# Multiplies of resident constants in TensorE's gaps, in a one-core Macaron block

## The chip, the cores and the metric

The kernel runs on one core of one Trainium2 chip. The metric is the device time of one execution in microseconds (us). The engines are PE (TensorE; its weight loads are shown apart as PEld), DVE (VectorE), ACT (ScalarE), POOL (GpSimd) and the DMA queues (SPq, issued by SyncE). The profile also gives the granted clock of TensorE as a share of 2.4 GHz: 1.00 is 2.4 GHz, 0.50 is 1.2 GHz.

## The reference

The input x is (2, 2048, 256) float32, so 4096 tokens of 256 channels. Three steps run one after the other:

```python
x = x + 0.5 * ffn(layernorm(x), Ws, bs, W1, b1, W2, b2)
x = x + attention(layernorm(x), W_qkv, b_qkv, W_proj, b_proj)   # 16 heads of 16, causal, rotary
x = x + 0.5 * ffn(layernorm(x), Ws, bs, W1, b1, W2, b2)

def ffn(x, ...):                       # N = 4096 tokens, E = 8 experts, F = 1024, k = 512
    route_prob = softmax(xf @ Ws + bs).T
    route_vals, routes = top_k(route_prob, k)          # each expert takes its 512 best tokens
    h = gelu(einsum('ekd,edf->ekf', xf[routes], W1) + b1)
    out = (einsum('ekf,efd->ekd', h, W2) + b2) * route_vals[..., None]
    return zeros.at[routes].add(out)
```

The result must keep float32 accuracy.

## The kernel before

The kernel is one program: constants, an FFN, the attention, the FFN again. Each FFN is the function `ffn`; its work on the five engines is written out by hand, one instruction list for each engine, and semaphores order the lists. Nothing plans or reorders the work: PE does what its list says, in that list's order.

An FFN has these stages, seen from PE's list:

- The layernorm. Blocks of 512 tokens are turned on PE (`turn_block`, L554) and multiplied by the router's weights (`logits`, L564). The second FFN also projects the attention's output (L577).
- The logits are turned (L607), DVE and ACT form the softmax, and PE turns the probabilities so that 128 partitions hold them by expert (L613).
- The bisection finds, for all eight experts together, the 512th largest probability. It has `DIGITS` = 15 steps. In each, DVE counts the probabilities above three candidates (L766, three instructions with their accumulator reads), PE sums the counts over partitions with one small f32 matmul, `same` x `cnt` with three columns (L619, into bank 1), and DVE takes a digit from the sums and forms the next candidates (L781, L783, L785). DVE waits for PE and PE for DVE in every step.
- The thresholds are turned (L622). PE forms each selected token's rank with bf16 matmuls (L629 to L638), ACT copying the totals between them.
- The compaction of an expert (`compact`, L648): DVE builds a one-hot table in two halves (L824), PE multiplies it with the token numbers and values, 32 matmuls into bank 2. DVE copies the sum out (L831), PE spreads it with the f32 matmul `slot_values` (L655), DVE reads gate and index (L837, L838), and POOL gathers the expert's 512 rows by indirect DMA (L427). Experts 0 and 1 are compacted ahead of the expert loop, the others inside it.
- `turn_gathered` (L663) turns the gathered rows of an expert. ACT and DVE split them, and the weights, into an upper and a rest part, so that three fast matmuls stand for a precise one (`product`, L670 to L672).
- The expert loop: `up(e)` makes 8 blocks of the hidden layer into banks 3 to 5 in turn; then come the next expert's `turn_gathered` and a compaction; then `down(e)` with its output in banks 6 and 7.

PSUM has eight banks, `ps[0]` to `ps[7]`. Bank 5 holds a turned block in the layernorm stage and next a hidden block in the expert loop. Between the two it lies unused. `same` (128x128) is one of the constants, and `b2` (the experts' output biases, on all partitions) is loaded ahead of the layernorm and kept for the whole FFN; PE waits for it with `w_small`.

A f32 matmul with f32 operands is recorded in the trace as two weight loads and two matmuls. The turnings (transposes) are recorded as one of each.

Of the kernel before, what the change touches and what calls it, by code (L numbers as in the profile page):

```python
# [52 lines left out]
DIGITS = 15  # L53
# [42 lines left out]
class Core:  # L96
# [8 lines left out]
    def sb(self, name, shape, dt=F32, ctx=None):  # L105
        self.names += 1
        at = -(-self.nc.sbuf_base // ALIGN) * ALIGN
        t = (ctx or self.ctx).enter_context(self.nc.sbuf_tensor(f"{name}_{self.names}", shape, dt))
        self.offsets[t.name] = at
        return t  # L110
# [149 lines left out]
def ffn(core, ps, const, X, x_dram, y_dram, xn_dram, out_dram, w):  # L260
# [3 lines left out]
    ident, same, before, ones, iota, digit_marks, digits_i, earlier, mates, slot_map = (  # L264
        const[k] for k in ("ident", "same", "before", "ones", "iota", "digit_marks", "digits_i", "earlier", "mates",
                           "slot_map"))
# [12 lines left out]
        pe="b1_turned projected xn_turned xT_used lg_turned probs_turned total_ready t_turned totals_ready ranked "  # L279
# [7 lines left out]
    with ExitStack() as mem:  # L287
# [12 lines left out]
        b2 = sb("b2", [P, E, C])  # L300
# [53 lines left out]
        with nc.Block() as block:  # L354
# [187 lines left out]
            def _(pe):  # L542
# [15 lines left out]
                def logits(part):  # L558

                    pe.wait_ge(s["xT_copied"], START + KC * 2 * (part + 1))  # L560
                    for k in range(KC):
                        for blk in (2 * part, 2 * part + 1):
                            at = blk % 4 * TILE
                            m = pe.matmul(lgTp[blk // 4][at:at + TILE, :], ws[:, k, :], xT[:, blk % 4, k, :],  # L564
                                          start=(k == 0), stop=(k == KC - 1))
                            if k == KC - 1:
                                m.then_inc(s["xT_used"], 1)
# [33 lines left out]
                                     ).then_inc(s["b1_turned"], 1)  # L601
                logits(PARTS - 1)

                for g in range(2):
                    pe.wait_ge(s["lgT_copied"], START + g + 1)
                    for c in range(CPB):
                        m = pe.transpose(lgp[g][:, c * P:(c + 1) * P], lgT[:, g, c * P:(c + 1) * P], ident[:, :])  # L607
                    m.then_inc(s["lg_turned"], 1)
# [3 lines left out]
                for k in range(2):  # L612
                    m = pe.transpose(turn[0][:, k * P:(k + 1) * P],  # L613
                                     pr[:, :, :].rearrange("p c e -> p (c e)")[:, k * P:(k + 1) * P], ident[:, :])
                m.then_inc(s["probs_turned"], 1)

                for i in range(DIGITS):
                    pe.wait_ge(s["counted"], START + i + 1)
                    pe.matmul(turn[1][:, 0:3], same[:, :], cnt[:, :], start=True, stop=True  # L619
                              ).then_inc(s["total_ready"], 1)  # L620
                pe.wait_ge(s["t_spread"], START + 1)
                pe.transpose(turn[0][:, 0:P], spread[:, :], ident[:, :]).then_inc(s["t_turned"], 1)  # L622

# [2 lines left out]
                for n in range(4):  # L626
                    if n == 2:
                        pe.wait_ge(s["masks_ready"], START + 2)
                    m = pe.matmul(totalp[:, n * P:(n + 1) * P], members[:, n * P:(n + 1) * P], ones[:, :],  # L629
                                  start=True, stop=True)  # L630
# [3 lines left out]
                for n in range(4):  # L634
                    m = pe.matmul(rank[:, n * P:(n + 1) * P], totals[:, n, :], earlier[:, :], start=False,
                                  stop=False)
                    if n >= 2:
                        m = pe.matmul(rank[:, n * P:(n + 1) * P], totals[:, n - 2, :], mates[:, :], start=False,  # L638
                                      stop=(n == 3))
                m.then_inc(s["ranked"], 1)  # L640

                def compact(e):
                    pe.wait_ge(s["mv_ready"], START + e + 1)
                    pe.wait_ge(s["flat_ready"], START + e)
                    for c in range(NC):
                        if c % (NC // 2) == 0:
                            pe.wait_ge(s["onehot_ready"], START + 2 * e + c // (NC // 2) + 1)
                        m = pe.matmul(slots[0:SC * NV, P:2 * P], mv[:, e, c, :, :].rearrange("p a v -> p (a v)"),  # L648
                                      hot[:, e % 2, c, :], start=(c == 0), stop=(c == NC - 1))
                    m.then_inc(s["compacted"], 1)  # L650

                def slot_values(e):
                    pe.wait_ge(s["flat_ready"], START + e + 1)
                    pe.wait_ge(s["idx_ready"], START + e)
                    pe.matmul(slots[:, 0:2 * SC], flat[:, :], slot_map[:, :], start=True, stop=True  # L655
                              ).then_inc(s["slots_ready"], 1)

                def turn_gathered(e):
                    pe.wait_ge(gathered[e % 2], 16 * SC * (e // 2 + 1))
                    pe.wait_ge(s["xT_ready"], START + KC * e)  # L660
                    for k in range(KC):
                        for c in range(SC):
                            m = pe.transpose(turn[k][:, c * P:(c + 1) * P], xg[:, e % 2, c, k * P:(k + 1) * P],  # L663
                                             ident[:, :])
                    m.then_inc(s["xg_turned"], 1)
# [33 lines left out]
                        if c == 0 and e + 2 < E:  # L699
                            slot_values(e + 2)  # L700

                for e in range(2):
                    compact(e)
                    slot_values(e)
                turn_gathered(0)
                pe.wait_ge(s["places_read"], START + 2)
                for e in range(E):
                    up(e)
# [910 lines left out]
```

## Time and profile before

| | us |
|---|---|
| median of 3 runs | 1375.96 (1374.4 to 1378.04) |
| profiled execution | 1374.07 |
| its span, first to last instruction | 1372.4 |
| PE busy | 1128.8 (82%) |
| DVE busy | 722.7 (53%) |
| ACT busy | 892.1 (65%) |
| POOL busy | 368.3 (27%) |
| mean granted TensorE clock | 0.912 |

The profile is of one execution. Busy time is the time in which an engine had an instruction running. A matmul's record runs to its modelled end and overlaps with the next one's. The first FFN takes the first 325 us, the attention lies from there to about 1030 us, and the second FFN fills the rest. A row of a timeline gives start and duration in us, engine, source line, operation, output and inputs, and in square brackets how long the engine had been idle and what ended that.

### The profile page before, as it was taken

Reading aid. Unit: us, or ns where it says so; the run is one execution under the profiler, and the core shown is the slowest. Engines: PE = TensorE matmul, PEld = TensorE weight load, DVE = VectorE, ACT = ScalarE, POOL = GpSimd, SP = SyncE. Lnnn points to the kernel's source line nnn. Section 1 sums busy time; section 2 is a strip of 40 time slices with the busy share of each in tenths; the row PEclk is TensorE's granted clock in tenths of the full one; section 3 lists DMA queues with packets and bytes.
Section 4 is the critical chain, followed back from the end, with each engine's and each line's share of the span. In section 5 each row is a group of like instructions: output and inputs, shape, how many; then the busy total and the mean of one; then the engine's idle time right before and its main releaser. Section 6 shows DMA issues by size and latency. Waiting matters only on the chain. (4 is left out here: it accounts for less than half of the span.)

```text
span 1372.4 us, 20248 instructions
## 1 busy us (share of the span) xinstructions
PE 1128.8 (82%) x7616; PEld 673.1 (49%) x7616; DVE 722.7 (53%) x1350; ACT 892.1 (65%) x1206; POOL 368.3 (27%) x421
## 2 busy tenths in 40 slices
PE   2436999994679759999999999999958525999996
PEld 1225988983345423333333333333317414898895
DVE  5577777752578822344241414233316577777762
ACT  4504456451448669999999999999963411645642
POOL 0004566551100211213121212112100004456652
PEclk9757999997789969999999999999989756999998
DMA  6901355442534978162543526170006711445542
GB/s 232 306 0 59 96 139 126 105 77 61 160 139 170 191 205 188 31 83 37 74 61 50 77 33 88 22 100 15 9 18 215 247 59 31 113 103 139 127 81 24
DMA packets 87916, 140.34 MB, mean 102 GB/s; under 512 B 9224, under 2 KB 63464, under 8 KB 84456
## 3 DMA queue, kind: packets, MB, share of 16 engines
q1 hardware_dynamic: 74824, 119.02, 34.9%
q0 software_dynamic: 12992, 20.00, 8.4%
q8 instruction: 62, 1.02, 0.3%
q14 instruction: 38, 0.31, 0.1%
HBM read 92.52 MB, written 46.40 MB: 101 GB/s over the span
## 5 line engine op out<-in xcount | busy, mean ns | idle before, releaser
L1315 ACT ACTIVATE probs<-psum 128x1024 f32<-128x1024 f32 (+3 forms) x640 | 509.1, 1001 | 11.3 <-PE psum L1419 8.9
L1434 PE MATMUL psum<-probs,v_ones 128*32 128x512 f32 (+3 forms) x2560 | 301.1, 543 | 0.6 <-ACT probs L1315 0.6
L1419 PE MATMUL psum<-q_rows,k_rows 49*128 49x512 f32 (+3 forms) x1280 | 250.9, 447 | 14.0 <-ACT probs L1315 11.1
L1419 PEld LDWEIGHTS psum<-q_rows,k_rows 49*128 49x128 f32 x1280 | 115.2, 185 | 284.5 <-ACT probs L1315 266.2
L1225 POOL TENSOR_SCALAR_AFFINE_SELECT probs<-probs 128x256 f32<-128x256 f32 x256 | 103.3, 410 | 449.3 <-ACT probs L1315 445.8
L427 POOL DMA_INDIRECT xg<-xn_dram,idx x64 | 123.6, 1931 | 343.2 <-DVE idx L838 328.5
L503 ACT ACTIVATE hT<-psum,b1T 128x512 f32<-128x512 f32 x128 | 88.1, 689 | 159.6 <-PE psum L672 159.6
L1548 DVE LOAD_MASK_SELECT den<-psum x32 | 0.4, 14 | 360.3 <-PE psum L1434 337.9
L670 PE MATMUL psum<-weights_upper,hT_upper 128*128 128x256 f32 x512 | 146.9, 287 | 0.0
L672 PE MATMUL psum<-weights_upper,hT_rest 128*128 128x256 f32 x512 | 144.4, 282 | 0.0
L671 PE MATMUL psum<-weights_rest,hT_upper 128*128 128x256 f32 x512 | 144.0, 281 | 0.0
L848 DVE TENSOR_TENSOR hT_rest<-hT,hT_upper 128x512 fp32r<-128x512 f32 x128 | 86.0, 690 | 68.6 <-ACT hT_upper L498 67.5
L670 PE MATMUL psum<-xgT_upper,weights_upper 128*128 128x512 f32 x256 | 102.7, 401 | 6.8 <-DVE xgT_rest L843 6.8
L1550 DVE RECIPROCAL rec<-den 128x512 f32<-128x512 f32 x32 | 107.3, 3353 | 1.1
L672 PE MATMUL psum<-xgT_upper,weights_rest 128*128 128x512 f32 x256 | 102.4, 400 | 0.0
L671 PE MATMUL psum<-xgT_rest,weights_upper 128*128 128x512 f32 x256 | 102.3, 400 | 0.0
L670 PEld LDWEIGHTS psum<-weights_upper,hT_upper 128*128 128x128 f32 x512 | 96.5, 188 | 1.9 <-DVE hT_rest L848 0.4
L671 PEld LDWEIGHTS psum<-weights_rest,hT_upper 128*128 128x128 f32 x512 | 96.4, 188 | 0.1
L672 PEld LDWEIGHTS psum<-weights_upper,hT_rest 128*128 128x128 f32 x512 | 96.4, 188 | 0.0
L1434 PEld LDWEIGHTS psum<-probs,v_ones 128*32 128x32 f32 x2560 | 50.5, 108 | 72.0 <-issue 54.8
L1338 PE MATMUL psum<-xnT,wqk 128*128 128x512 f32 x128 | 64.3, 654 | 18.7 <-ACT qk_biased L1251 18.0
L498 ACT CAST hT_upper<-hT 128x512 fp32r<-128x512 f32 x128 | 76.5, 610 | 0.0
(179 smaller groups left out, 1479.7 us busy)
## 6 DMA issues: line engine op xcount, KB each, us to landing
weights<-in_L_ffn_W_dram SPq DMA_DIRECT2D x32, 1024.0 KB, 6.0
qk_dram<-qk_parts SPq DMA_DIRECT2D x16, 1024.0 KB, 6.4
q_rows<-qk_dram SPq DMA_DIRECT2D x42, 256.0 KB
k_rows<-qk_dram SPq DMA_DIRECT2D x42, 256.0 KB
xn_dram<-weights SPq DMA_DIRECT2D x8, 1024.0 KB, 4.6
X<-in_L_attn_x_dram SPq DMA_DIRECT2D x8, 512.0 KB, 7.6
x_dram<-X SPq DMA_DIRECT2D x1, 4096.0 KB, 17.2
X<-x_dram SPq DMA_DIRECT2D x8, 512.0 KB, 8.3
```

The costliest lines, as they stand in the source:

```text
L427: pool.indirect_dma_start(out=xg[:, e % 2, k, :], out_offset=None, in_=xn_dram, in_offset=bass.IndirectOffsetOnAxis(ap=idx[:, e % NIDX, k: ...
L498: act.copy(h_upper[:, f, :], hT[:, f, :]).then_inc(s["h_hi"], 1)
L503: act.activation(hT[:, f, :], hps[f % 3][:, :], ACT.Gelu_apprx_tanh, bias=b1T[:, e, f:f + 1]).then_inc(s["h_done"], 1)
L670: pe.matmul(out, a[0], b[0], start=first, stop=False)
L671: pe.matmul(out, a[0], b[1], start=False, stop=False)
L672: return pe.matmul(out, a[1], b[0], start=False, stop=last)
L848: dve.tensor_tensor(h_rest[:, f, :], hT[:, f, :], h_upper[:, f, :].bitcast(F32), ALU.subtract).then_inc(s["h_split"], 1)
L1225: pool.affine_select(blk, blk, [[0, 2], [1, P]], ALU.is_ge, 0.0, base=0, channel_multiplier=-1).then_inc(s["masked"], 1)
L1315: act.activation(pr_[:, n % RING_P, :, c0:BLK], src[:, n % RING_S, :, c0:BLK], ACT.Exp, scale=SCALE).then_inc(s["expd"], 1)
L1419: m = pe.matmul(ps[2 * (n % RING_S) + tl][:, c0:BLK], kr[rows, g % 2, pr, kt * P:(kt + 1) * P], qr[rows, g % 2, pr, q * BLK + c0:(q + 1) * ...
L1434: m = pe.matmul(ps[6 + blk % 2][32 * j:32 * j + 32, c0:BLK], va[:, b * TC + kt, (h0 + j) * VW:(h0 + j) * VW + 32], pr_[:, (n + j // 2) % R ...
L1550: dve.reciprocal(rec[:, r, :], den[:, r, :]).then_inc(s["rec_ready"], 1)
```

## The change

A helper `keep_clock(n)` is added to PE's list in `ffn`. It issues n f32 matmuls of the constant `same` with 512 columns of `b2` into bank 5. They signal no semaphore and wait for none, and their result is read by nothing. The helper is called at five kinds of place: behind the turning of the probabilities (1), behind the count matmul of each bisection step but the last (1 each, 14 in all), behind the ranking (2), behind the first expert's slot multiply (3), and behind the turning of the first gathered rows (2). The loop over the first two experts is written out for that; its order stays. DVE, ACT, POOL and SP keep their lists. Both FFNs get the change.

```diff
+                spare = b2[:, 0:2, :].rearrange("p e c -> p (e c)")
+
+                def keep_clock(n):
+
+                    for _ in range(n):
+                        pe.matmul(ps[5][:, :], same[:, :], spare, start=True, stop=True)
+
...
                 m.then_inc(s["probs_turned"], 1)
+                keep_clock(1)
 
                 for i in range(DIGITS):
                     pe.wait_ge(s["counted"], START + i + 1)
                     pe.matmul(turn[1][:, 0:3], same[:, :], cnt[:, :], start=True, stop=True
                               ).then_inc(s["total_ready"], 1)
+                    if i + 1 < DIGITS:
+                        keep_clock(1)
...
                 m.then_inc(s["ranked"], 1)
+                keep_clock(2)
...
-                for e in range(2):
-                    compact(e)
-                    slot_values(e)
+                compact(0)
+                slot_values(0)
+                keep_clock(3)
+                compact(1)
+                slot_values(1)
                 turn_gathered(0)
+                keep_clock(2)
                 pe.wait_ge(s["places_read"], START + 2)
```

## Rows read from the trace of the kernel before

**Rows 1.** The page: PE's busy time, and the clock in 40 slices.

```profile
PE 1128.8 (82%) x7616; PEld 673.1 (49%) x7616; DVE 722.7 (53%) x1350; ACT 892.1 (65%) x1206; POOL 368.3 (27%) x421
...
PEclk9757999997789969999999999999989756999998
```

**Rows 2.** PE's waits in both expert loops: us in total, times, longest.

```profile
PE psum L670 <- DVE xgT_rest L843: 3.4, 1, 3.4
...
PE psum L670 <- DVE xgT_rest L843: 3.5, 1, 3.5
```

**Rows 3.** Stretches, first FFN: length, PE busy (records), clock, DMA share, GB/s.

```profile
48.90:92.00 43.10, 9.91 (x33) 0.50 0.45 152
92.00:96.00 4.00, 2.04 (x12) 0.50 0.00 0
...
100.00:103.50 3.50, 3.25 (x32) 0.50 0.00 0
103.50:106.90 3.40, 0.60 (x5) 1.00 0.00 0
...
110.30:113.70 3.40, 2.80 (x26) 0.50 0.14 39
113.70:117.10 3.40, 2.05 (x19) 0.99 0.16 43
117.10:119.90 2.80, 0.00 (x1) 0.51 0.16 47
119.90:123.95 4.05, 4.05 (x10) 0.50 0.11 32
123.95:128.00 4.05, 4.05 (x19) 1.00 0.22 65
```

**Rows 4.** Stretches of the second FFN, and one of the attention.

```profile
1086.50:1130.00 43.50, 9.99 (x34) 0.50 0.40 136
...
1157.40:1161.60 4.20, 4.13 (x10) 0.50 0.13 37
...
386.80:390.20 3.40, 1.89 (x5) 1.00 0.72 223
```

**Rows 5.** Timeline of the bisection's first two steps, PE and DVE.

```profile
52.30 0.59 PE L619 MATMUL psum<-cnt,consts 128*128 128x3 f32 x2 [1.94 <-DVE junk L766]
...
54.97 0.50 PEld L619 LDWEIGHTS psum<-cnt,consts 128*128 128x128 f32 x2 [2.17 <-DVE junk L766]
54.97 0.59 PE L619 MATMUL psum<-cnt,consts 128*128 128x3 f32 x2 [2.09 <-DVE junk L766]
55.60 0.16 DVE L781 SCALAR_TENSOR_TENSOR keep<-psum,consts 128x3 int32<-128x3 f32 x1 [0.60 <-PE psum L619]
```

**Rows 6.** Timeline of the attention's projection: the first at clock 0.50, the second at 1.00.

```profile
374.54 2.08 PE L1338 MATMUL psum<-xnT,wqk 128*128 128x512 f32 x2 [7.41 <-ACT qk_biased L1251]
...
363.53 3.60 PE L1338 MATMUL psum<-xnT,wqk 128*128 128x512 f32 x8
```

**Rows 7.** Timeline of PE from the first compaction to the expert loop.

```profile
99.79 1.87 PE L648 MATMUL psum<-hot,mv 128*20 128x128 bf16 x16 [4.73 <-DVE hot L824]
101.91 1.80 PE L648 MATMUL psum<-hot,mv 128*20 128x128 bf16 x16 [0.25 <-DVE hot L824]
...
110.66 1.87 PE L648 MATMUL psum<-hot,mv 128*20 128x128 bf16 x16 [6.18 <-DVE hot L824]
...
112.76 1.51 PE L648 MATMUL psum<-hot,mv 128*20 128x128 bf16 x16 [0.24 <-DVE hot L824]
...
119.90 0.77 PE L670 MATMUL psum<-xgT_upper,weights_upper 128*128 128x512 f32 x1 [3.39 <-DVE xgT_rest L843]
```

**Rows 8.** Timeline at clock 1.00: a slot multiply, and a compaction inside the loop.

```profile
104.08 0.39 PE L655 MATMUL psum<-consts,flat_slots 128*128 128x8 f32 x2 [0.37 <-DVE flat_slots L831]
...
133.98 1.95 PE L648 MATMUL psum<-hot,mv 128*20 128x128 bf16 x32
```

## The prediction

> **What bounds the kernel now.** I read the page first. PE is busy for 82% of the span and its granted clock row has dips, in slices 2, 3, 10, 12 and 33 to 35 above all, where PE's busy digits are low too [rows 1]. Then the waits of PE inside the two expert loops. From the first expert product (119.9 and 1157.5 us) to the end of each FFN, PE waits once only, ahead of its first matmul [rows 2]. So each expert loop is one unbroken train of matmuls, and a microsecond taken away ahead of it or out of it moves everything behind it, down to the last scatter. The attention between the two FFNs isn't touched. Third, the table of stretches ahead of the first loop: during the 43 us of the bisection the clock is at 0.50 (1.2 GHz) with PE busy for 9.91 us. It comes up only behind the first compaction's matmuls, falls in the empty stretch behind them, comes up again with the second compaction, falls once more, and the first 4.05 us of the expert loop run at 0.50 [rows 3]. The second FFN repeats it: 43.5 us of bisection at 0.50 and 4.20 us of the expert loop at 0.50 [rows 4].
>
> What sets the time ahead of the loop is DVE, not PE: the three counts of a bisection step, the one-hot tables, the splits. PE is on that path only with short pieces that DVE waits for. One step of the bisection is 2.67 us from one count matmul's start (L619) to the next: 0.59 us of PE and 2.09 us in which PE is idle and DVE works [rows 5].
>
> **The change part by part.** It removes nothing, waits for nothing new and signals nothing. It puts 22 multiplies of 128x128 by 128x512 f32 into bank 5 per FFN (1 + 14 + 2 + 3 + 2), 44 in all. The operands have lain in memory since before the logits, and bank 5 is read by nobody until the expert loop overwrites it. So the cost can only be PE's own queue: a multiply that isn't done when the next real matmul's operands are ready.
>
> Size of one multiply. The qkv projection has the same form; each is recorded as two matmuls. From idle at the half clock such a pair takes 2.08 us, first issue to last result; at the full clock eight records (four multiplies) take 3.60 us, 0.90 each [rows 6]. Behind another matmul at the half clock the array is held for a little under 2.08, since the last result's way out overlaps with what follows; estimate 1.7 to 2.08.
>
> Does it fit? (a) Behind the turned probabilities: gap 1.94 us in the trace [rows 5]; nothing lost, or 0.14 once at worst. (b) In the bisection, 14 per FFN: gap 2.09 against at most 2.08 [rows 5, 6]. It fits, by little, and at the full clock with more than 1 us to spare. (c) Two behind the ranking: at most 4.16 in a gap of 4.73. (d) Three behind the first slot multiply: at most 6.24 at the half clock in 6.18, but the clock is full there (1.00 from 103.5 on), so 2.7. (e) Two behind the turning of the first gathered rows: 1.8 at the full clock and at most 4.16 at the half, in 3.39 [rows 3, 7]. At worst 0.8 us late per FFN, in a case where the clock would come up earlier all the same. I put the cost of all edits at 0 and keep 0.14 + 0.8 per FFN, 1.9 us, as the other end. DVE's instructions stay as they are. It reads bank 1 while bank 5 is written.
>
> What the full clock is worth at each place, if it is there:
> (1) Start of the expert loop. 10 matmuls in 4.05 us at 0.50 against 19 in 4.05 us at 1.00 [rows 3]: 4.05 x (1 - 10/19) = 1.9 us, and 4.13 x (1 - 10/19) = 2.0 in the second FFN [rows 4]. Together 3.9 us, all on the path, since PE never waits again [rows 2]. What is next late is ScalarE's table load and first GELU; the product of a third block is what would wait for them, and three banks are between.
> (2) Compactions. The second half of the 32 matmuls is ahead of DVE's copy: 1.80 us in the first, 1.51 in the second (where the clock came up on the way) [rows 7], against 0.98 for 16 at the full clock, from 32 in 1.95 [rows 8]. 0.8 + 0.5 = 1.3 us per FFN, 2.7 in all.
> (3) Bisection. The count matmul takes 0.59 us at the half clock; the slot multiply L655, the same two weight loads with 8 columns for 3, takes 0.39 at the full one [rows 5, 8]. 0.20 us a step, DVE waiting in each: 15 steps, two FFNs, 6.0 us. The ranking and two transposes add perhaps 0.5.
> Everything: 3.9 + 2.7 + 6.5 = 13.1 us. The other end: nothing.
>
> By the Trainium skill (TensorE: Matmul & The Clock Gate, Single matmul latency) the fixed part of a matmul is about the same at both clocks, 183 and 166 ns; with three columns a step would then win only some 35 ns and (3) 1 us in place of 6. The trace disagrees as far as it can: 0.59 against 0.39 for a pair with its weight loads.
>
> Which parts come true? (1) most surely. The clock is at 1.00 while the gathered rows are turned (113.7 to 117.1) and falls in the empty 2.8 us behind them [rows 3]. With two multiplies right there PE works on to about 118.1, and the products come at 119.9. The stretch most like it is 386.8 to 390.2 in the attention: four records of this very form, PE busy 1.89 us with the rest empty, and the clock stayed at 1.00 over it [rows 4]. I take the whole 3.9. (2) Three multiplies at the full clock end at about 107.2, and the second compaction starts at 110.7, an empty stretch as long as the one in which the clock fell; the two behind the ranking end at about 98.5 with the compaction at 99.8. No row tells which of the two comes out at the full clock: I take half, 1.3 us. (3) The open one. The clock starts low, so the multiply must lift it. What lifted it in the rows was an unbroken train (32 compaction matmuls, expert products). In the bisection it would be pulses at the half clock with pauses, and once the clock is up each pulse takes half as long and the pauses double, so it may well fall back. I take 0.
> Sum: 3.9 + 1.3 = 5.2 us. Against the profiled execution (1374.07 us, of which the span is 1372.4) that gives 1368.9. That execution lies 1.9 us under the median of the three runs, 1375.96, and is the lowest of all four, so I forecast 1375.96 - 5.2 = 1370.8 us for the median.
>
> **The rivals.** (A) Forecast: loop start and half of the compactions, bisection at 0.50. 1370.8, own range 1368.5 to 1373.5.
> (B) The pulses lift the clock in the bisection too. For it: PE goes from 0.59 us to some 2.3 us busy out of 2.67, and the second compaction's stretch (2.80 busy in 3.40) ended with the clock up [rows 3]. Against: much of that is the count matmul's latency, with three columns. In and out of the full clock about half of the time: 5.2 + 3 = 8.2, 1367.8. Up throughout, 13.1: 1362.9.
> (C) The change doesn't do what it says: the last two multiplies don't hold the clock either. The product starts 1.8 us after they end, and with no train between the clock may drop just as now. Against it is the attention's stretch. Then at most the compactions' 1.3: 1374.7 to 1376.
> (D) Slower. At the half clock the multiply outlasts DVE's gap and each total comes late. For it: 2.08 against 2.09 [rows 5, 6], and the next count matmul's two weight loads, 0.50 us, now lie beneath its own matmuls and may have to wait for the multiply's end. 0.50 x 28 = 14 us lost with the loop start's gain kept: 1375.96 + 14 - 5.2 = 1384.8. It decides from 5.2 / 28 = 0.19 us a step. Against it: in every train of the trace the next weights are loaded beneath the running matmul, and 2.08 counts the last result's way out.
>
> **How the numbers follow.** A 0.52, B 0.28 (0.18 partly, 0.10 throughout), C 0.13, D 0.07. Two runs of this kernel can be told apart from about 0.3%, 4.1 us, on. A's 5.2 lies close to that bound: 0.37 of its 0.52 faster, 0.15 the same. B is faster but for 0.01, C the same, D slower. Faster 0.64, same 0.29, slower 0.07. The range goes from B up throughout (1363.5) to C (1375.3); D and a little of each end lie outside.
>
> **What would show it.** In the changed kernel's table of stretches: the first four microseconds of both expert loops at 1.00, with 17 or more matmuls; the loops' starts (119.9, 1157.5) at most 1 or 2 us earlier. A count matmul pair at 0.59 says that the bisection stayed at the half clock, at 0.39 that it came up (B). A step still at 2.67 us says that the multiply fits; 2.8 or more is D, and PE's wait ahead of L619 would be gone. PE waiting for nothing at L648 or L670 would be edits (c) to (e) overrunning. The forecast is wrong if the loops still begin at 0.50, or if the bisection's 43 us change by more than 1 us either way.

## The result: 0.34% faster, from the start of the two expert loops

| | us |
|---|---|
| before, median of 7 runs | 1375.96 |
| changed, median of 7 runs | 1371.50 (1369.61 to 1373.9) |
| ratio | 0.9966, 95% interval 0.9954 to 0.9978 |
| profiled execution of the changed kernel, its span | 1369.6 |

The change wins 4.5 us. 1370.8 was predicted. A second timing of both kernels gave 0.9964 (0.9951 to 0.9977).

The page of the changed kernel, PE's busy time and the clock in 40 slices, answers to [rows 1]:

```profile
PE 1198.5 (88%) x7704; PEld 688.4 (50%) x7704; DVE 722.7 (53%) x1350; ACT 891.5 (65%) x1206; POOL 365.9 (27%) x421
...
PEclk9759999997789969999999999999988857999998
```

PE is busy for 70 us more, of which nothing is useful work, and the span is shorter. The clock row has changed in four digits only: slice 4 rose from 7 to 9 (103 to 137 us, the first compactions and the first loop's start), slice 34 from 6 to 7 (the same place of the second FFN), slices 31 and 32 are one down and one up. The bisections' slices, 2, 3 and 33, are as low as before. The table of stretches shows it more sharply (columns as in [rows 3]; the last two rows are of the second FFN):

```profile
48.90:92.00 43.10, 38.06 (x63) 0.51 0.46 155
...
100.00:103.50 3.50, 2.11 (x32) 1.00 0.00 0
103.50:106.90 3.40, 3.06 (x8) 1.00 0.00 0
...
110.30:113.70 3.40, 2.40 (x29) 0.63 0.15 43
113.70:117.10 3.40, 3.03 (x17) 0.50 0.14 39
...
119.90:123.95 4.05, 3.82 (x17) 1.00 0.16 45
...
1087.40:1124.90 37.50, 34.32 (x56) 0.50 0.43 147
1155.90:1160.00 4.10, 4.10 (x18) 1.00 0.21 50
```

Beside [rows 3, 4]: PE's busy time in the first FFN's bisection went from 9.91 to 38.06 us of 43.1, and the clock stayed at the half level. Both expert loops now begin at 1.00. The timeline of PE around the bisection's second step and from the first compaction to the loop answers to [rows 5, 7]:

```profile
55.32 0.59 PE L627 MATMUL psum<-cnt,consts 128*128 128x3 f32 x2 [0.17 <-DVE junk L780]
...
55.77 2.06 PE L609 MATMUL psum<-b,consts 128*128 128x512 f32 x2
55.94 0.16 DVE L795 SCALAR_TENSOR_TENSOR keep<-psum,consts 128x3 int32<-128x3 f32 x1 [0.61 <-PE psum L627]
...
58.00 0.59 PE L627 MATMUL psum<-cnt,consts 128*128 128x3 f32 x2 [0.17 <-DVE junk L780]
...
95.25 3.06 PE L609 MATMUL psum<-b,consts 128*128 128x512 f32 x4
100.19 1.05 PE L659 MATMUL psum<-hot,mv 128*20 128x128 bf16 x16 [1.88 <-DVE hot L838]
102.30 1.06 PE L659 MATMUL psum<-hot,mv 128*20 128x128 bf16 x16 [1.06 <-DVE hot L838]
...
112.42 1.88 PE L659 MATMUL psum<-hot,mv 128*20 128x128 bf16 x16 [1.00 <-DVE hot L838]
115.11 1.95 PE L674 MATMUL psum<-consts,xg 128*128 128x128 f32 x8
116.85 2.45 PE L609 MATMUL psum<-b,consts 128*128 128x512 f32 x4
120.13 0.47 PE L681 MATMUL psum<-xgT_upper,weights_upper 128*128 128x512 f32 x1 [0.83 <-DVE xgT_rest L857]
```

L609 is the multiply. It starts 0.45 us behind the count matmul's start, beneath its end, and its record ends 0.17 us ahead of the next count matmul. The step is 2.68 us from start to start, as before. So the gap was just wide enough, and the count pair still takes 0.59. In the first FFN the clock was up in the first compaction (1.05 and 1.06 for 16 matmuls, against 1.87 and 1.80 in [rows 7]). It fell in the second compaction, so the turning of the gathered rows took 1.95 us, against 1.09 before, and part of what was won at the first compaction was given back. The two last multiplies then ran until the clock was up, ahead of the first product.

In the second FFN the product (L681) follows the multiplies with no idle time ahead of it. The prediction had named that as the sign of an overrun, so DVE's part (L857) has to be looked at:

```profile
1154.17 2.62 PE L609 MATMUL psum<-b,consts 128*128 128x512 f32 x4
...
1155.08 1.29 DVE L857 TENSOR_TENSOR xgT_rest<-psum,xgT_upper 128x512 fp32r<-128x512 f32 x2
...
1156.62 0.47 PE L681 MATMUL psum<-xgT_upper,weights_upper 128*128 128x512 f32 x1
```

DVE ends at 1156.37 and the product begins 0.25 us later. In the kernel before that lag is 0.26 us in both FFNs. So the multiplies filled the gap to its end and held nothing back.

Cutting both executions at the same instructions gives the account. Each number is the difference of two starts in the trace (the last of the expert loop is the end of its last product), first FFN / second FFN, in us:

| stage | before | changed | a second profile of it |
|---|---|---|---|
| turned probabilities to first count matmul | 2.63 / 2.63 | 2.63 / 2.38 | 2.37 / 2.38 |
| first to last count matmul | 37.72 / 37.72 | 37.76 / 37.75 | 37.76 / 37.77 |
| last count matmul to first compaction | 9.78 / 9.78 | 9.80 / 9.78 | 9.78 / 9.78 |
| first compaction to first product | 20.10 / 20.48 | 19.94 / 20.29 | 19.93 / 20.82 |
| expert loop | 202.81 / 202.85 | 200.84 / 200.84 | 200.86 / 200.83 |

The loops give 1.97 + 2.01 = 3.98 us, the compactions 0.35, the rest of the touched stages 0.2: 4.5 us, the difference of the medians. That the two agree so closely is partly chance: the 0.2 ahead of the first count comes in e2 too, which has no multiplies there (2.37 us in both FFNs), and the second profile of the changed kernel gives 4.2 us by the same cuts, with the compactions 0.17 slower than before. The two profiled spans differ by only 2.8, because the stages that the change does not touch (layernorms, attention) took about 1.7 us longer in the changed kernel's profile.

### The profile page after: what moved, and what is told of

The parts are those of the page before. It is cut to its first block and busy times, and to the rows that moved or that the text cites. A ratio compares the mean times of both kernels' runs of the same rounds, so it can differ in the third digit from the quotient of the medians.

```text
span 1369.6 us, 20424 instructions
## 1 busy us (share of the span) xinstructions
PE 1198.5 (88%) x7704; PEld 688.4 (50%) x7704; DVE 722.7 (53%) x1350; ACT 891.5 (65%) x1206; POOL 365.9 (27%) x421
## 5 line engine op out<-in xcount | busy, mean ns | idle before, releaser
L681 PE MATMUL psum<-weights_upper,hT_upper 128*128 128x256 f32 x512 | 147.1, 287 | 0.0
L681 PE MATMUL psum<-xgT_upper,weights_upper 128*128 128x512 f32 x256 | 101.1, 395 | 0.8 <-DVE xgT_rest L857 0.8
L681 PEld LDWEIGHTS psum<-weights_upper,hT_upper 128*128 128x128 f32 x512 | 96.5, 188 | 1.9 <-DVE hT_rest L862 0.4
L609 PE MATMUL psum<-b,consts 128*128 128x512 f32 x88 | 80.3, 1030 | 0.0
```

The costliest lines, as they stand in the source:

```text
L609: pe.matmul(ps[5][:, :], same[:, :], spare, start=True, stop=True)
L681: pe.matmul(out, a[0], b[0], start=first, stop=False)
```

## The experiments

All ratios are against the kernel before on the same chip, in five rounds; the interval is the 95% one. The kernels ran on different chips, so their ratios can be compared better than their medians.

**Where the gain is: one group of multiplies at a time.** Four kernels, each the changed one with some calls left out:

```diff
 # e1_loop_only: 4 multiplies left
                 m.then_inc(s["probs_turned"], 1)
-                keep_clock(1)
...
-                    if i + 1 < DIGITS:
-                        keep_clock(1)
...
                 m.then_inc(s["ranked"], 1)
-                keep_clock(2)
...
                 slot_values(0)
-                keep_clock(3)
```
```diff
 # e2_no_bisection: 14 left
                 m.then_inc(s["probs_turned"], 1)
-                keep_clock(1)
...
-                    if i + 1 < DIGITS:
-                        keep_clock(1)
```
```diff
 # e3_bisection_only: 30 left
                 m.then_inc(s["ranked"], 1)
-                keep_clock(2)
...
                 slot_values(0)
-                keep_clock(3)
...
                 turn_gathered(0)
-                keep_clock(2)
```
```diff
 # e7_compactions_only: 10 left
                 m.then_inc(s["probs_turned"], 1)
-                keep_clock(1)
...
-                    if i + 1 < DIGITS:
-                        keep_clock(1)
...
                 turn_gathered(0)
-                keep_clock(2)
```

> Only the two multiplies behind the first turned rows are kept, 4 of the 44. Theory T (the gain is the expert loop's start at 2.4 GHz, and the bisection's multiplies bring nothing): both loops start at clock 1.00, saving 1.9 to 2.0 us each, 3.9 in all, so about 1372 us beside a kernel before at 1376; bisection and compactions as before. In this kernel the compactions have no multiplies, so a difference to the changed kernel (1371.5) of up to 1 us is theirs. Rival R1 (the gain comes from compactions and ranking, the loop start's clock is chance): 1375 or more here. Rival R2 (the multiplies do nothing, the difference is something like code layout): 1376.

> The changed kernel without the 15 multiplies behind the turned probabilities and in the bisection, so 7 of 22 per FFN remain. Theory T: the same time as the changed kernel, 1371.5 (1371 to 1372), with the count matmul pairs at 0.59 us in both. Rival R3 (the bisection's multiplies carry activity into the ranking and first compaction, whose second half took 1.06 us in place of 1.80): 1 to 2 us slower than the changed kernel. Rival R4 (the multiplies in the bisection cost something, being 0.2 us short of the gap): 0.5 us or more faster.

> Only the 15 multiplies per FFN behind the turned probabilities and in the bisection are kept. Theory T: 1376, no change, the clock at 0.50 over the bisection in both FFNs and both loops starting at 0.50. If the bisection's multiplies had a part in the gain (R3), 1374 to 1375.

> Only the two multiplies behind the ranking and the three behind the first slot multiply are kept, 10 of the 44. Theory T: the loops start at the half clock as before, the compactions win half of 2.7 us: 1.3 us, ratio 0.999, not to be told from no change. Rival R1 (these five carry the gain): ratio 0.9966 or under.

| kernel | multiplies | median us | before there, us | ratio (interval) | expert loops, us |
|---|---|---|---|---|---|
| only at the loop | 4 | 1372.76 | 1377.30 | 0.9959 (0.9947 to 0.9971) | 202.38 / 200.83 |
| all but the bisection's | 14 | 1372.36 | 1377.30 | 0.9965 (0.9953 to 0.9978) | 200.89 / 200.84 |
| only the bisection's | 30 | 1376.01 | 1377.30 | 0.9993 (0.9981 to 1.0006) | 202.89 / 203.11 |
| only ranking and compactions | 10 | 1375.09 | 1376.15 | 0.9991 (0.9982 to 1.0001) | 202.28 / 202.88 |
| all (second timing) | 44 | 1372.12 | 1376.15 | 0.9964 (0.9951 to 0.9977) | 200.86 / 200.83 |

Within the intervals four multiplies carry the whole gain and the 30 of the bisection none of it: with those alone the time is that of before, and without them it is that of the change. R1 and R2 fall. R3 and R4 speak of 0.5 to 2 us, and two intervals of 1.8 us to either side can't shut them out by themselves; but the two ratios lie 0.0001 apart, the bisection's cut is 37.76 us with the multiplies and 37.70 without, and the clock in e3 shows nothing carried over. The stretches, as in [rows 3]: first the bisection of the kernel that has only its multiplies there, up to its turned rows, and its first loop's start; then the first loop's start of the kernel that has only the loop's.

```profile
49.70:114.60 64.90, 47.77 (x139) 0.50 0.31 103
120.30:124.40 4.10, 4.06 (x10) 0.50 0.21 61
```

```profile
120.30:124.40 4.10, 4.10 (x12) 0.65 0.21 63
```

47.77 us of work in 64.9 left the clock at 0.50. The second row is the miss among these: I had expected both loops at 1.00, and in this profile the first one got 0.65, its clock up when the products began and down for 3.4 us a little later. Its loop took 202.38 us. In the second FFN, with 1.76 us of nothing behind them, the clock stayed up. Two multiplies with 2.06 us of nothing behind them are not a sure hold. The timed runs of this kernel are no worse for it than the others, within an interval of 1.6 us to either side.

**Why the bisection stayed slow: heavier pulses.** Two kernels add to the bisection's multiply, and nothing else. First e4_heavier, then e5_two:

```diff
+                def keep_half(n):
+
+                    for _ in range(n):
+                        pe.matmul(ps[5][:, 0:256], same[:, :], spare[:, 0:256], start=True, stop=True)
+
...
                     if i + 1 < DIGITS:
                         keep_clock(1)
+                        keep_half(1)
```
```diff
                     if i + 1 < DIGITS:
-                        keep_clock(1)
+                        keep_clock(2)
```

> The changed kernel with a second, 256-column multiply behind the 512-column one in each bisection step but the last. At 1.2 GHz the two don't fit in DVE's gap: each step that runs at the half clock gets some 0.3 us longer. Theory T (the clock stayed down in the bisection because the pulses were too light with their pauses): the clock rises within one to three steps and stays up, the count pair takes 0.39 us, the step 2.48 in place of 2.68, so 12 steps x 0.20 less 0.6 = 1.8 to 2.4 us per FFN, about 4 us under the changed kernel: 1367.5. Rival R5 (f32 multiplies behind a small matmul don't lift the clock in a stage in which DVE works, whatever their number): clock 0.50, every step 0.3 us longer, 28 x 0.3 = 8 us slower: 1380.

> The changed kernel with two 512-column multiplies behind each count matmul but the last, in place of one. At the half clock two take 3.4 us against a gap of 2.1, at the full one 1.8. Theory T: the first one or two steps take some 3.8 us in place of 2.68, then the clock is up and stays up, steps of 2.48; gain over the changed kernel 13 x 0.20 - 1.5 = 1.1 us per FFN, about 1369 us. Rival D of the prediction, in its pure form (the overrun is paid in each step): 28 x 1.1 = 31 us slower than the changed kernel.

e4 gave 0.9947 (0.9926 to 0.9968), 1370.0 us, e5 0.9960 (0.9948 to 0.9972), 1371.5 us. The timeline of PE in e4's first steps, a stretch of its bisection, and PE's timeline in e5's first steps:

```profile
51.50 0.59 PE L632 MATMUL psum<-cnt,consts 128*128 128x3 f32 x2 [0.23 <-DVE junk L786]
51.95 2.06 PE L609 MATMUL psum<-b,consts 128*128 128x512 f32 x2
53.80 1.06 PE L614 MATMUL psum<-b,consts 128*128 128x256 f32 x2
54.65 0.43 PE L632 MATMUL psum<-cnt,consts 128*128 128x3 f32 x2
...
57.16 0.39 PE L632 MATMUL psum<-cnt,consts 128*128 128x3 f32 x2 [0.37 <-DVE junk L786]
...
59.63 0.39 PE L632 MATMUL psum<-cnt,consts 128*128 128x3 f32 x2 [0.69 <-DVE junk L786]
```

```profile
55.60:89.70 34.10, 23.28 (x79) 1.00 0.34 123
```

```profile
51.45 0.58 PE L627 MATMUL psum<-cnt,consts 128*128 128x3 f32 x2 [0.32 <-DVE junk L780]
51.90 3.76 PE L609 MATMUL psum<-b,consts 128*128 128x512 f32 x4
55.45 0.43 PE L627 MATMUL psum<-cnt,consts 128*128 128x3 f32 x2
...
57.96 0.38 PE L627 MATMUL psum<-cnt,consts 128*128 128x3 f32 x2
```

L614 is the multiply of 256 columns. The first step of e4 is 3.15 us long, of e5 4.00: the multiplies overrun DVE's gap and the total comes late, as rival D had it. In the second step the clock comes up, and from then on the pair takes 0.39 us and the step 2.47. So the overrun is paid once, and R5 and D's pure form (31 us) fall. First to last count matmul takes 35.72 us in e4 in both FFNs (2.0 saved in each) and 36.56 / 36.36 in e5.

Against the change that is 4.0 us saved in e4's trace, and the ratio moved by 0.0019, 2.6 us (the intervals overlap). Part went into the next stage: first compaction to first product took 20.45 / 21.19 us, against 19.94 / 20.29, with the clock at 0.50 at the start of the first compaction in both FFNs and of the second in one. Both kernels fell short of what I had expected of them, 1367.5 us for e4 and 1369 for e5. In e5 the bisection's saving came (1.2 / 1.4 us against the change), and the same next stage, 20.40 / 21.18 us, gave 1.3 us of it back; its median lies 0.6 us under that of the change on the same chip, which the intervals don't tell from nothing. That nothing between bisection and ranking holds the clock is my reading of it; the next kernel fills these gaps too, but with all others at once.

**Everything filled.** e6_dense is the change with every gap of the stage filled more closely, sized for a PE at the full clock; `keep_part(n)` is one multiply of n columns:

```diff
+                keep_clock(2)                      # behind the turned logits
                 ...
                 keep_clock(1)                      # behind the turned probabilities
+                keep_part(256)
                 for i in range(DIGITS):
                     ...
-                    if i + 1 < DIGITS:
-                        keep_clock(1)
+                    keep_clock(1)
+                    if i + 1 < DIGITS:
+                        keep_part(256)
                 ...
+                keep_part(128)                     # behind the turned thresholds
+                keep_part(64)                      # behind the first rank matmul
-                keep_clock(2)                      # behind the ranking
+                keep_clock(4)
+                keep_part(256)                     # between the halves of compactions 0 and 1
-                keep_clock(3)                      # behind slot_values(0)
+                keep_clock(6)
-                keep_clock(2)                      # behind turn_gathered(0)
+                keep_clock(3)
```

> All gaps of the stage filled for a PE at the full clock: two multiplies behind the turned logits, 512 + 256 columns in each bisection step, 512 behind the last, small ones (128 and 64 columns) behind the turned thresholds and the first rank matmul, four behind the ranking, 256 columns between the two halves of the first two compactions, six behind the first slot multiply, three behind the turned gathered rows. Theory T: clock at 1.00 from the logits to the end of each FFN; everything of the prediction's sum is earned, 3.9 (loop starts) + 2.7 (compactions) + 6.0 (bisection) + 0.5 = 13 us under the kernel before: ratio 0.9905, about 1363.5 us. Where the clock is down by chance at the start, one or two steps pay 0.3 us. Rival R6 (each added multiply delays what follows it by a few tens of ns, or slows DVE's PSUM reads): less than 8 us gained, with the clock at 1.00.

It took 1361.9 us, ratio 0.9887 (0.9872 to 0.9901). Its stretches: bisection, then to the first product, then the loop's start.

```profile
51.40:86.30 34.90, 24.96 (x85) 1.00 0.46 156
86.30:114.40 28.10, 21.96 (x125) 1.00 0.08 24
114.40:118.50 4.10, 4.08 (x18) 1.00 0.23 67
```

By size nearly all of the prediction's sum of 13.1 us is there, though not term by term: the compactions give 1.8 of 2.7. The bisection takes 35.00 us in each FFN (5.4 saved in all, 6.0 summed), the stretch to the compaction 9.11 (1.3 saved), compaction to product 18.91 / 19.92 (1.8), the loops 200.82 / 201.16 (3.7), and 0.5 ahead of the first count (e2, which has no multiplies there, shows the same 2.37 us in both FFNs, so these 0.5 may be no gain of the fillers). That is 12.7 us from these cuts, 14.2 by the medians. R6 falls: DVE's chain is no slower, with PE busy for 24.96 of 34.90 us beside it. In the second FFN the clock fell at 1144.24 us, in the turning of the gathered rows and just behind PE's wait for them, and the three last multiplies, then at the half clock, were late:

```profile
1143.83 1.62 PE L685 MATMUL psum<-consts,xg 128*128 128x128 f32 x8 [0.86 <-DMA xg<-xn_dram,idx]
1145.24 3.94 PE L609 MATMUL psum<-b,consts 128*128 128x512 f32 x6
...
1146.30 1.27 DVE L868 TENSOR_TENSOR xgT_rest<-psum,xgT_upper 128x512 fp32r<-128x512 f32 x2
...
1148.62 0.80 PE L692 MATMUL psum<-xgT_upper,weights_upper 128*128 128x512 f32 x1
```

DVE's part (L868) had ended at 1147.57, and the product came 1.05 us later, against 0.26 where nothing is late: 0.8 us lost. The next kernel fills that wait too:

```diff
                 slot_values(1)
+                keep_part(256)
                 turn_gathered(0)
```

> The dense version with one more multiply of 256 columns per FFN, in the wait for the gathered rows between the second expert's slot multiply and the first turning. In the dense version's second FFN the clock fell there and the three last multiplies, at the half clock, held the first product back. Theory T: the clock stays at 1.00 there, both loops take 200.8 us; 0.3 to 1 us under the dense version: ratio 0.988. Rival R8 (that fall was not from the empty wait): the same stretch at 0.50 in one of the two FFNs again and no gain.

It took 1361.44 us, 0.9889 (0.9871 to 0.9907). In its profile the clock was at 1.00 from the second bisection to the loop, and the second FFN's compaction to product took 19.12 us in place of 19.92. The loops took 200.93 / 200.96. The 0.8 us is in the profile, but the timed runs can't tell it from nothing. Nor is R8 ruled out: e6 had kept the full clock in its first FFN without that piece, so two FFNs of one profile may be chance. Both versions beat the changed kernel by 0.8%.

**One part of the dense version undone.** e9 takes the 256-column piece out of the bisection steps again and leaves all else of e6.

> The dense version with one part undone: each bisection step has the 512-column multiply alone again, as in the changed kernel, and enters the bisection at the full clock. Theory T: at the full clock one multiply leaves more than half of each step empty, so the clock falls in the first few steps and doesn't come back before the ranking: 2 x 2.4 to 2.7 us slower than the dense version, 1367 us, ratio 0.992 to 0.993, count pairs mostly at 0.59. Rival R7 (what kept the bisection down in the changed kernel was only that it began there at the half clock): the clock stays up, same time as the dense version, 0.9887.

It took 1372.35 us, 0.9968 (0.9958 to 0.9979): 10.5 us over the dense version (10.9 over e8 on the same chip), where 5 were expected. The stretches first: the bisection's start, then the rest of it.

```profile
52.00:57.00 5.00, 2.75 (x9) 1.00 1.01 308
57.00:87.00 30.00, 27.10 (x45) 0.53 0.35 124
```

The steps are 2.47, 2.47, 2.48, 2.63 and then 2.68 us: the clock began at 1.00, fell in the fourth step and didn't come back. R7 falls. The light multiply neither lifts the clock nor holds it. That accounts for 4.2 us of bisection. Another part is an overrun, at the last gap in the second FFN, PE and DVE:

```profile
1152.14 1.97 PE L683 MATMUL psum<-consts,xg 128*128 128x128 f32 x8 [1.81 <-DMA xg<-xn_dram,idx]
1153.90 4.80 PE L609 MATMUL psum<-b,consts 128*128 128x512 f32 x6
...
1154.81 1.29 DVE L866 TENSOR_TENSOR xgT_rest<-psum,xgT_upper 128x512 fp32r<-128x512 f32 x2 [1.03 <-ACT xgT_upper L522]
...
1158.14 0.80 PE L690 MATMUL psum<-xgT_upper,weights_upper 128*128 128x512 f32 x1
```

DVE's part ended at 1156.10 and the product began at 1158.14, 2.04 us later against 0.26 where nothing is late: 1.8 us lost behind three multiplies that had been sized for the full clock and ran at the half. In the first FFN the lag was 0.99, 0.7 lost. From the last count matmul to the compaction took 9.90 us against 9.11, twice, and the second FFN's compaction to product 22.08 against 19.92. With the bisection that is 8.7 of the 10.5 us (4.2 + 1.6 + 2.2, and 0.7 in the first FFN's compactions); the first loop took 0.5 more, and the rest lies in stages that the kernels share.

## Why the prediction was right, and where it was not, point by point

- **The bound.** Each expert loop is a train without a wait, so its start is worth its full price. Right: 3.9 us summed from the record counts, 3.98 measured between first and last product.
- **Cost of the multiplies, 0.** Right. The edge I had seen, 2.08 against 2.09 us, is real but was drawn too tight: the multiply starts beneath the count matmul and PE is still idle 0.17 us ahead of the next. The step grew by 0.003 us. The sign that the prediction named for an overrun, a product without idle time ahead of it, did appear, in the second FFN; it was no sign, for the product came 0.25 us behind DVE as before. Rival D's mechanism exists, at its place, as soon as the pulses are longer (e4's and e5's first step, e9's last gap). As put, with a price on each of 28 steps, it doesn't occur, because work dense enough to overrun also brought the clock up.
- **Term 1, how the loop's start comes to the full clock.** The value was right, the way partly wrong. I had argued that the clock is at 1.00 while the gathered rows are turned and that the two multiplies hold it. In both profiles of the changed kernel it was at 0.50 there in both FFNs, and the multiplies lifted it. In e1, where they had to hold it alone, they did so in one FFN of two. That two multiplies at the full clock hold it until the product is the step that failed; the stretch of the attention on which it leaned [rows 4] was one case in which the clock stayed. In the two profiles of the change and in e2 the clock was at 0.50 at the turned rows in all six FFNs, PE worked on nearly up to the product, and the loops took 200.83 to 200.89 us. So the gain came through lifting the clock, and that the value was met is in part luck.
- **Term 2, compactions, 1.3 us.** A little over-sized, as far as the scatter lets one say. First compaction to first product is 20.66 us on average over the six FFNs of the three kernels without multiplies there (before, e1, e3) and 20.18 over the eight FFNs of the four with them (both profiles of the change, e2, e7): 0.5 per FFN, 1.0 in all. Single FFNs lie from 20.10 to 21.17 and from 19.93 to 20.82, and the time of e7, which has only these multiplies, can't be told from no change. Where one compaction is won, the turned rows at the half clock give some of it back.
- **Term 3, bisection, 0.** Right, and now shown from both sides: pairs at 0.59 throughout, the clock at 0.50 even with PE busy for 34.32 of 37.50 us. Rival B, at 0.28, rested on a comparison of busy times (2.3 of 2.67 us beside 2.80 of 3.40), and that misled. Its price was right, though: 0.20 us a step is what e4, e6 and e8 earned (2.68 to 2.47). What lifts the clock in e4's and e5's first step, the greater weight of the multiplies or the overrun that leaves PE no pause, these runs don't separate.
- **Rival C**, at 1374.7 to 1376, is the time of e7 (1375.09), a kernel without the two last multiplies. The changed kernel doesn't show it: both its loops begin at 1.00.
- By the Trainium skill (TensorE: Matmul & The Clock Gate, Single matmul latency) the fixed part of a single bf16 matmul is 183 ns at the half clock and 166 at the full one; by an estimate from these figures a bisection step would win 0.035 us. The runs gave 0.20, so it doesn't carry over to a f32 pair that starts with its weight loads.

What stays open is how the timed runs share out between the loop's start held in one FFN or in both: a profile is one execution, and the loop's clock in e1 differed between its own two FFNs. The two loops of e1's profile save 0.43 + 2.02 us, while its timed runs show the whole gain.

## What to carry to other kernels

If a train of matmuls follows a stage in which TensorE idles, look up the clock of the train's first microseconds in the table of stretches; half of that time is on offer, and here two multiplies right ahead of the train earned it, while one in each step of the bisection earned nothing. If small matmuls lie on a chain with another engine, the full clock is worth having in each link, but here that took heavier filling of each step, and of the gaps behind it too. Such filling is fragile: one stage left too light (e9) cost 10.5 of the 14 us. 4.2 were lost in that stage and 1.6 in the next, and 2.9 between first compaction and first product, most of it where the fillers, sized for the full clock, overran their gaps at the half one.

## What the runs showed of the hardware

- A f32 pair of 128x128 by 128x3 takes 0.59 us at 1.2 GHz and 0.39 at 2.4 GHz (e4): a matmul with almost no columns gains a third. Each of its weight loads takes 310 ns in the kernel before (L619) and 188 in e6 (L633), medians of 60.
- 38.06 us of PE work in the 43.1 us of the changed kernel's bisection left the clock at the half level, 23.28 in 34.1 us at the full level (e4) left it at the full one, and with one multiply a step the full level was lost (e9, fourth step). The clock's level did not follow the busy time that the profile shows. The Trainium skill says that "the default state is throttled, and activity releases the throttle" (TensorE: Matmul & The Clock Gate, Part 1): the rises in the rows shown here agree in that each followed PE work, but the work in the changed kernel's bisection brought none within it.
- DVE reading PSUM and SBUF beside a PE that writes another bank for most of the time (24.96 of 34.90 us in e6) was not slowed: the step of e6 is 2.47 us, the 2.68 of before less the 0.20 of the count pair, and DVE's count instruction takes 476 ns there (L791) and 475 before (L766).
